# Item adapters by GpSimd row gathers and TensorE transposes instead of 64 one-hot products

## The chip, the cores and the metric

The program runs on one core of a Trainium2 chip. Its engines are TensorE (PE in the profile; its weight loads are the row PEld), VectorE (DVE), ScalarE (ACT), GpSimd (POOL) and SyncE (SP); ACT, POOL and SP also issue DMAs, written ACTq, POOLq and SPq in a timeline. The metric is the device time in microseconds (us) of one execution. Lower is better.

## The reference

Two layers are applied to 4096 tokens of 256 features (64 items of 64 tokens):

```
# layer 0: adapter, chosen by the item's domain_id (16 adapters)
hidden = gelu(x @ down_W.T + down_b)                    # 256 -> 64
hidden = hidden @ expert_W[id].T + expert_b[id] + domain_emb[id]   # 64 -> 64, one matrix per item
x      = layernorm(hidden @ up_W.T + up_b + x) * gamma + beta      # 64 -> 256
# layer 1: layer norm, norm over the item's 64 tokens, style from subject_id, then experts
h      = itemnorm(layernorm(x)) * softplus(gamma[item]) + beta[item]
gates, idx = top_2(softmax(h @ router_w))               # 8 experts
y      = sum over the two: gate * (relu(h @ W1[e] + b1[e]) @ W2[e] + b2[e])   # 256 -> 1024 -> 256
out    = x + y
```

An id outside 0 to 15 leaves `hidden` as it is: row 16 of the table `adapter_w` is an identity matrix for that. Each of its 17 rows is one 64x64 matrix, 4096 numbers.

## The kernel before, in words

The tokens go in 8 groups of 512 (8 items each). Python loops unroll iterations `i` = 0 to 8; in iteration `i` the adapter works on group `i`, the two norms on group `i-1`, routing on group `i-2` and the scatter of its rows on group `i-3`. Each engine has its own program in a fixed order, and semaphores tie them. Afterwards 39 tiles of routed rows (256 or 128 rows) go through the experts on TensorE, one after another, and GpSimd adds their results to the output.

**Preparing the item matrices.** `wsel` holds one transposed 64x64 matrix per item, 64 of them side by side on 64 partitions. In iteration 0, `item_rows` makes the item's bias and embedding, then the two down products run, and then `select` multiplies pieces of `table` by the one-hot matrix `hot_w`: 32 products of fp32, each written as two passes in the profile, in 4 batches of 8. ScalarE and VectorE each copy half of a batch to `wsel` (`copy_selected`). Only then can the first adapter product (`wsel` by `act`) start.

**The expert weights.** 32 chunks of 128x1024 numbers are loaded into a ring of 4 `stage` slots by SP, cut to a high half by ScalarE (`cut_high`, which writes `w_high`) and to the rest by VectorE (`cut_low`, which writes `w_low`). `CUTS` says how many chunks each iteration cuts: 8 in the first, 3 in each later one. The load of chunk `q` waits until the low half of chunk `q-4` is cut:

```
for q, slot, turn in chunks(i)[some]:
    wait(sp, w_low_ready, q - STAGES + 1)
    sp.dma_start(stage[:, slot], expert_w[q])...
```

In ScalarE's program of an iteration all of the iteration's chunks come before `item_norm` (group `i-2`) and `layer_norm` (group `i-1`). In VectorE's program `cut_low` comes after `norm_shift`, the last step ahead of `layer_norm`, and before the routing steps (`best_two` and what follows).

**GpSimd.** In each iteration it computes two reciprocal roots for group `i-1` (`rstd`), those of the items of group `i-2` (`item_rstd`), and issues 8 indirect DMAs that scatter the rows of group `i-3`.

**Names for the timeline.** L663 transposes x; L628 to L630 item rows; L675 the item's addition; L680 down; L640 `select`; L692 the adapter products; L700 and L701 up and the residual; L892 and L899 ScalarE's copy of the transposed x and gelu; L1133 and L1138 moments; L552 the reciprocal root; L1110 the third style step; L1160 `norm_shift`; L930 `layer_norm`; L730 the transposes of its result; L1223 the first routing step (`best_two`); L910 `item_norm`; L885 `cut_high`; L1216 `cut_low`; L561 scatters; L592 adds into the output; L808 and L824 the expert products.

## Time and profile before

| | |
|---|---|
| time, median of 3 | 609.42 us (607.57 to 610.88) |
| the profiled execution's own time | 613.87 us |
| its span | 612.0 us |
| busy PE, DVE, ACT, POOL | 538.7, 379.6, 277.1, 241.0 us |
| clock granted to TensorE, mean | 0.917 of full speed |

The profile is of one execution, so sums of its durations stand against 613.87 us, not against the median. The first 190 us or so are the unrolled groups, the rest the expert tiles. A timeline row gives start, duration, engine, line and operation, shapes, count, and in brackets how long the engine had been idle and what ended that. A product of fp32 shows as two MATMUL records.

### The profile page before, as it was taken

How to read it: one execution, taken by the hardware profiler on the slowest of the kernel's cores; microseconds unless marked ns; L12 is line 12 of the kernel's file. 1: busy time of each engine (PE TensorE's matmuls, PEld its weight loads, DVE VectorE, ACT ScalarE, POOL GpSimd, SP SyncE). 2: the span in 40 equal slices, each digit the busy share in tenths (PEclk: the TensorE clock that was granted, in tenths of full speed). 3: DMA queues.
4: the chain of work that ended last, by engine and by line, in shares of the span. 5: the costliest groups of instructions: out<-in, count | busy, mean ns of one | idle time of the engine just before them, and what ended most of it. 6: DMA issues, size and time to landing. Idle time of an engine off the chain costs nothing.

```text
span 612.0 us, 15656 instructions
## 1 busy us (share of the span) xinstructions
PE 538.7 (88%) x4402; PEld 449.5 (73%) x4403; DVE 379.6 (62%) x1233; ACT 277.1 (45%) x628; POOL 241.0 (39%) x208
## 2 busy tenths in 40 slices
PE   5988886988718995989999999999999999999992
PEld 3755654656515785868888888888888888898781
DVE  2575989988885864528766464645455554645542
ACT  3547766657732552222544343425243434334431
POOL 2000478888874055352333232424232332324222
PEclk7678889778859797999999999999999999999997
DMA  9455446575434224442466353553434252424312
GB/s 241 148 184 173 134 132 216 180 237 191 151 144 129 47 45 97 52 88 37 74 90 96 53 87 52 47 59 43 60 40 64 35 69 35 60 26 54 41 25 25
DMA packets 78092, 57.54 MB, mean 94 GB/s; under 512 B 51347, under 2 KB 71700, under 8 KB 77908
## 3 DMA queue, kind: packets, MB, share of 16 engines
q1 hardware_dynamic: 63698, 38.37, 25.1%
q0 software_dynamic: 13296, 17.83, 18.2%
q10 hardware_dynamic: 1058, 0.85, 0.7%
q8 instruction: 20, 0.33, 0.2%
q14 instruction: 20, 0.16, 0.1%
HBM read 23.18 MB, written 24.55 MB: 78 GB/s over the span
## 4 chain that ended last, share of the span: by engine, by line
PE 57%; POOL 18%; issue 9%; DVE 7%; DMA 4%; another core or an unknown queue 2%; ACT 2%; SPq 1%; DVEq 0%; ACTq 0%; POOLq 0%
PE banks L824 25%; PE banks L808 25%; POOL queues L561 10%; POOL rsT L569 3%; POOL rs L552 2%; PE banks L640 2%; DMA out<-hT,token 2%; POOL out L592 2%; DVE stats L1133 1%; PE banks L700 1%; DMA uw<-up_b 1%; PE banks L701 1%; PE banks L680 1%; DVE stage L1451 1%
## 5 line engine op out<-in xcount | busy, mean ns | idle before, releaser
L592 POOL DMA_INDIRECT out<-hT,token x71 | 114.5, 1612 | 246.7 <-ACT hT L1014 206.9
L808 PE MATMUL banks<-nb,w_high 128*128 128x256 f16 (+1 forms) x1248 | 195.2, 264 | 2.9 <-DMA nb<-queues 2.3
L824 PE MATMUL banks<-w_high,stage 128*128 x1136 | 191.3, 275 | 3.7 <-issue 2.0
L808 PE MATMUL banks<-nb,w_low 128*128 128x256 f16 (+1 forms) x624 | 162.6, 263 | 0.9 <-issue 0.8
L824 PE MATMUL banks<-w_low,stage 128*128 x568 | 155.9, 274 | 0.0
L998 ACT ACTIVATE xb<-banks,feat 128x256 f32<-128x256 f32 (+1 forms) x312 | 119.7, 454 | 55.3 <-PE banks L808 35.4
L808 PEld LDWEIGHTS banks<-nb,w_high 128*128 x1248 | 114.2, 98 | 21.9 <-issue 5.4
L824 PEld LDWEIGHTS banks<-w_high,stage 128*128 128x128 f16 x1136 | 110.9, 99 | 19.9 <-issue 6.3
L1014 ACT ACTIVATE hT<-act,gate 128x256 f32<-128x256 f32 x71 | 32.6, 501 | 188.0 <-DVE act L1478 184.7
L1451 DVE CAST stage<-xb 128x512 f16<-128x512 f32 (+1 forms) x156 | 66.7, 427 | 61.5 <-ACT xb L998 31.1
L1453 DVE TENSOR_TENSOR stage<-xb,stage 128x512 f16<-128x512 f32 (+1 forms) x156 | 100.7, 646 | 5.3
L561 POOL DMA_INDIRECT queues<-h_rows,slot x64 | 74.9, 1170 | 25.3 <-issue 17.5
L1478 DVE SCALAR_TENSOR_TENSOR act<-banks,rb 128x256 f32<-128x256 f32 x71 | 27.2, 420 | 92.5 <-PE banks L824 88.7
L808 PEld LDWEIGHTS banks<-nb,w_low 128*128 x624 | 60.9, 98 | 6.8 <-issue 0.7
L824 PEld LDWEIGHTS banks<-w_low,stage 128*128 128x128 f16 x568 | 56.0, 99 | 7.4 <-issue 0.6
L1216 DVE SCALAR_TENSOR_TENSOR w_low<-stage,w_high 128x1024 f16<-128x1024 f32 x32 | 37.6, 1222 | 2.8 <-ACT w_high L885 2.8
L569 POOL TENSOR_TENSOR rsT<-varT,minus_half 128x8 f32<-128x8 f32 x16 | 26.6, 1677 | 24.9 <-DVE varT L1176 24.8
L885 ACT ACTIVATE w_high<-stage 128x1024 f16<-128x1024 f32 x32 | 33.4, 1054 | 5.3 <-DMA stage<-expert_w 3.4
L700 PE MATMUL banks<-uw,dom 65*128 65x256 f32 x64 | 26.9, 512 | 4.8 <-ACT dom L904 4.8
L550 POOL TENSOR_SCALAR rs<-mv 128x4 f32<-128x4 f32 x16 | 4.9, 305 | 65.9 <-DVE mv L1138 65.6
L701 PE MATMUL banks<-xb,ident 128*128 128x256 f32 x64 | 25.9, 497 | 0.0
L930 ACT ACTIVATE nb<-rb,shift,rs 128x256 f32<-128x256 f32 x32 | 16.6, 589 | 13.6 <-DVE shift L1160 13.6
(186 smaller groups left out, 525.5 us busy)
## 6 DMA issues: line engine op xcount, KB each, us to landing
stage<-expert_w SPq DMA_DIRECT2D x32, 512.0 KB
xb<-x SPq DMA_DIRECT2D x8, 512.0 KB
out<-rb SPq DMA_DIRECT2D x8, 512.0 KB
queues<-pad_row SPq DMA_DIRECT2D x9, 260.0 KB
out<-hT,token POOLq DMA_INDIRECT x71
queues<-h_rows,slot POOLq DMA_INDIRECT x64
rb<-exp_b SPq DMA_DIRECT2D x1, 1024.0 KB, 5.2
nb<-queues SPq DMA_TRANSPOSE x39
```

The source lines that it names most:

```text
L561: nc.gpsimd.indirect_dma_start(out=queues, out_offset=bass.IndirectOffsetOnAxis(ap=slot[:, i.par, t, k:k + 1], axis=0), in_=h_rows[:, i.pa ...
L569: nc.gpsimd.tensor_tensor(rsT[:, of_c], varT[:, of_c], minus_half[:, of_c], ALU.pow).then_inc(rsT_ready, 1)
L592: nc.gpsimd.indirect_dma_start(out=out, out_offset=bass.IndirectOffsetOnAxis(ap=token[:, i.par, s:s + 1], axis=0), in_=yg[:, i.par, s, :], ...
L700: nc.tensor.matmul(ps_u[:, t, :], dom[:, t * P:(t + 1) * P], uw[:], start=True, stop=False)
L808: last = nc.tensor.matmul(ps_in(i, c), w[:, at], features(i)[:, v, k, :], start=(n == 0), stop=(n == 3 * DC - 1))
L824: last = nc.tensor.matmul(ps_out(i.par)[:, s, :], v[:, i.par, c, s * P:(s + 1) * P], w[:, at], start=(n == 0), stop=(n == 3 * FC - 1))
L885: nc.scalar.activation(w_high[:, bass.ds(q * CHUNK, CHUNK)], stage[:, slot], ACT.Copy, scale=WSCALE).then_inc(w_high_ready, 1)
L998: last = nc.scalar.activation(hid[:, c, 0:i.rows], ps_in(i, c), ACT.Relu, scale=1.0 / WSCALE, bias=feat[:, bass.ds(e * FC + (B1 + c), 1)])
L1014: nc.scalar.activation(yg[:, i.par, s, :], yb[:, s, :], ACT.Copy, scale=gate[:, i.par, s:s + 1]).then_inc(gated, 1)
L1216: V.scalar_tensor_tensor(w_low[:, w], stage[:, slot], WSCALE, w_high[:, w], ALU.mult, ALU.subtract).then_inc(w_low_ready, 1)
L1451: V.tensor_copy(hid_high[:, i.par, s, r], hid[:, s, r]).then_inc(split_high, 1)
L1453: V.tensor_tensor(hid_low[:, i.par, s, r], hid[:, s, r], hid_high[:, i.par, s, r], ALU.subtract).then_inc(split_low, 1)
```

## The change

The item matrices come from memory already picked. `adapter_w` is read as a table of 17x64 rows of 64 numbers. `row_no` holds for each partition and pair of items a row number, and one indirect DMA on GpSimd's queue (`gather`) fetches 128 rows, which are the two matrices of a pair, into `wrows`. Four such gathers make a group of 8 items; 32 make all. Sixteen (groups 0 to 3) are issued before anything else of the loop, and eight each at the end of iterations 1 and 2. TensorE turns a group's four pairs by four transposes (`turn_rows`), ScalarE copies them to `wsel` by one instruction (`copy_adapters`). `turn_rows(i+1)` stands behind the up products of iteration `i`.

Besides, the down products of group 0 come ahead of `item_rows`; the loads of ids and of the small tables move from SP's queue to ScalarE's; the gelu table is loaded before them; and `CUTS` becomes 4, 5, 5, 3, 3, 3, 3, 3, 3, since four chunks no longer fit beside the products that went.

```diff
-CUTS = [8, 3, 3, 3, 3, 3, 3, 3, 3]
+CUTS = [4, 5, 5, 3, 3, 3, 3, 3, 3]
+GATHERS = GROUP // T // 2
...
+                def gather(g):
+                    for n in range(g * GATHERS, (g + 1) * GATHERS):
+                        nc.gpsimd.indirect_dma_start(
+                            out=wrows[:, n * A:(n + 1) * A], out_offset=None, in_=table_rows,
+                            in_offset=bass.IndirectOffsetOnAxis(ap=row_no[:, n:n + 1], axis=0)).then_inc(rows_loaded[g], 16)
+                pool.wait_ge(rows_known, 2)
+                for g in range(4):
+                    gather(g)
...
+                    if i.g == 1 or i.g == 2:
+                        gather(2 * i.g + 2)
+                        gather(2 * i.g + 3)
...
-                def select():
-                    pe.wait_ge(table_loaded, 32)
-                    for b in range(SELECTS):
...
-                        for k in range(8):
-                            q = b * 8 + k
-                            last = nc.tensor.matmul(banks[:, 4 + b % 2, k * ITEMS:(k + 1) * ITEMS],
-                                                    table[:, q * 2 * A:(q + 1) * 2 * A], hot_w, start=True, stop=True)
+                def turn_rows(g):
+                    pe.wait_ge(rows_loaded[g], GATHERS * 16)
+                    wait(pe, adapters_copied, g)
+                    if g == 2:
+                        pe.wait_ge(net_ready, 5)
+                    wait(pe, low_ready, g - 3)
+                    for k in range(GATHERS):
+                        n = g * GATHERS + k
+                        last = nc.tensor.transpose(banks[0:A, 4, k * PAIR:(k + 1) * PAIR], wrows[:, n * A:(n + 1) * A],
+                                                   ident[:])
+                    last.then_inc(rows_turned, 1)
                 def style_layer(k):
+                    pe.wait_ge(adapters_copied, 2)
...
+                def copy_adapters(g):
+                    sc.wait_ge(rows_turned, g + 1)
+                    nc.scalar.activation(wsel[:, g * GI * A:(g + 1) * GI * A], banks[0:A, 4, :],
+                                         ACT.Copy).then_inc(adapters_copied, 1)
                 def body(i):
...
                     if i.g == 0:
+                        activate(s1)
+                        copy_adapters(0)
                         cut_high(i, slice(0, 1))
-                        activate(s1)
-                        for b in range(SELECTS):
-                            cut_high(i, slice(b + 1, b + 2))
-                            copy_selected(b)
                         adapted(s1)
-                        cut_high(i, slice(SELECTS + 1, None))
+                        cut_high(i, slice(1, None))
+                        copy_adapters(1)
                         return
...
+                    if 1 < i.g < GROUPS - 1:
+                        copy_adapters(i.g + 1)
                     if s2 is not None:
                         layer_norm(s2)
...
+                    if i.g == 1:
+                        copy_adapters(2)
```

TensorE's program at the start of iteration 0, before; bracketed names are the semaphores it waits for:

```order
L663 MATMUL banks<-ident,xb 128x128 x7
L628 MATMUL banks<-w_high 64x64 [waits hot_ready,early_loaded]
L629 MATMUL banks<-w_high 64x64
L630 MATMUL banks<-w_high 64x64
L675 MATMUL banks<-ident,item_add 64x512 [waits net_ready,dom_row]
L680 MATMUL banks<-xT,dw 64x512 [waits xT_ready] x2
L640 MATMUL banks<-w_high,w_low 128x64 [waits table_loaded]
L640 MATMUL banks<-w_high,w_low 128x64 x15
L640 MATMUL banks<-w_high,w_low 128x64 [waits select_copied1,select_copied0]
L640 MATMUL banks<-w_high,w_low 128x64 x7
```

The same place in the changed kernel, as far as the first adapter products (L718):

```order
L685 MATMUL banks<-ident,xb 128x128 x7
L703 MATMUL banks<-xT,dw 64x512 [waits xT_ready,down_loaded]
L703 MATMUL banks<-xT,dw 64x512 [waits xT_ready]
L647 MATMUL banks<-w_high 64x64 [waits hot_ready,early_loaded]
L648 MATMUL banks<-w_high 64x64
L649 MATMUL banks<-w_high 64x64
L661 MATMUL banks<-ident,w_low 64x128 [waits rows_loaded0]
L661 MATMUL banks<-ident,w_low 64x128 x3
L693 MATMUL banks<-ident,item_add 64x512 [waits net_ready,dom_row]
L718 MATMUL banks<-act,w_low 64x64 [waits act_ready,adapters_copied]
```

The down products moved ahead of the item rows, and four transposes stand where `select` was.

ScalarE's program in iteration 2, before, from the gelu of group 2 (L899) to the layer norm of group 1 (L930):

```order
L899 ACTIVATE act<-banks,ab 64x512 [waits down_done]
L885 ACTIVATE w_high<-stage 128x1024 [waits stage_loaded0]
L904 ACTIVATE dom<-banks 64x512 [waits up_done,adapt_done]
L885 ACTIVATE w_high<-stage 128x1024 [waits stage_loaded1]
L910 ACTIVATE hT<-hT,aff_c,aff_a 128x64 [waits aff_ready0]
L910 ACTIVATE hT<-hT,aff_c,aff_a 128x64 x7
L930 ACTIVATE nb<-rb,shift,rs 128x256 [waits nT_done,shift1_ready]
```

The same stretch in the changed kernel (gelu L928, item norm L939, layer norm L959):

```order
L928 ACTIVATE act<-banks,ab 64x512 [waits down_done]
L914 ACTIVATE w_high<-stage 128x1024 [waits stage_loaded2]
L933 ACTIVATE dom<-banks 64x512 [waits up_done,adapt_done]
L914 ACTIVATE w_high<-stage 128x1024 [waits stage_loaded3]
L914 ACTIVATE w_high<-stage 128x1024 [waits stage_loaded0]
L914 ACTIVATE w_high<-stage 128x1024 [waits stage_loaded1]
L939 ACTIVATE hT<-hT,aff_c,aff_a 128x64 [waits aff_ready0]
L939 ACTIVATE hT<-hT,aff_c,aff_a 128x64 x7
L979 ACTIVATE w_low<-banks 64x512 [waits rows_turned]
L959 ACTIVATE nb<-rb,shift,rs 128x256 [waits nT_done,shift1_ready]
```

Two more chunks, the last of them in the slot that the iteration's first chunk used (`stage_loaded1`), and the copy of the item matrices now stand ahead of the two norms.

GpSimd's program behind its constants, in the changed kernel (before, only the L550 and L552 rows stood there, as L555 and L557 here):

```order
L580 DMA w_low<-adapter_w,row_no 128x64 [waits rows_known]
L580 DMA w_low<-adapter_w,row_no 128x64 x15
L555 TENSOR_SCALAR rs<-mv 128x4 [waits mv0_ready]
L557 TENSOR_TENSOR rs<-rs,minus_half 128x4 [waits ve0_ready]
L555 TENSOR_SCALAR rs<-mv 128x4 [waits mv1_ready]
L557 TENSOR_TENSOR rs<-rs,minus_half 128x4 [waits ve1_ready]
L580 DMA w_low<-adapter_w,row_no 128x64 x8
```

Sixteen gathers are ahead of the first reciprocal root, and eight behind those of iteration 1.

## Rows read from the trace of the kernel before

**Rows 1.** The page's chain that ended last, shares by line.

```profile
PE banks L824 25%; PE banks L808 25%; POOL queues L561 10%; POOL rsT L569 3%; POOL rs L552 2%; PE banks L640 2%; DMA out<-hT,token 2%; POOL out L592 2%; DVE stats L1133 1%; PE banks L700 1%; DMA uw<-up_b 1%; PE banks L701 1%; PE banks L680 1%; DVE stage L1451 1%
```

**Rows 2.** Waits of POOL from 76 to 190: total, times, longest.

```profile
POOL rs L550 <- DVE mv L1138: 9.5, 2, 8.6
```

**Rows 3.** Timeline of POOL: the root that ends the wait, then scatters.

```profile
78.87 0.23 POOL L550 TENSOR_SCALAR rs<-mv 128x4 f32<-128x4 f32 x1 [8.62 <-DVE mv L1138]
...
107.68 2.13 POOL L561 DMA_INDIRECT queues<-h_rows,slot  x1 [0.20 <-issue]
110.12 1.86 POOL L561 DMA_INDIRECT queues<-h_rows,slot  x1 [0.30 <-issue]
112.28 0.96 POOL L561 DMA_INDIRECT queues<-h_rows,slot  x1 [0.30 <-issue]
```

**Rows 4.** Timeline of the start, until TensorE waits for its first tables.

```profile
6.18 1.28 ACT L892 ACT_TABLE_LOAD   x1 [6.05 <-issue]
...
7.29 1.18 PE L663 MATMUL banks<-ident,xb 128*128 128x128 f32 x8 [1.95 <-DMA xb<-x]
```

**Rows 5.** DMA issues: queue, count, KB, us from issue to landing.

```profile
out<-hT SPq DMA_DIRECT2D x1, 128.0 KB, 3.5
...
w_high<-subject_ids SPq DMA_DIRECT2D x1, 8.0 KB, 7.2
```

**Rows 6.** Timeline, iteration 0 and into iteration 1.

```profile
13.45 1.94 PE L675 MATMUL banks<-ident,item_add 128*64 128x512 f32 x2 [0.53 <-DVE w_high L1089]
...
15.18 3.45 PE L680 MATMUL banks<-xT,dw 128*64 128x512 f32 x4
...
18.57 11.04 PE L640 MATMUL banks<-w_high,w_low 17*128 17x64 f32 x64
...
31.05 1.93 PE L692 MATMUL banks<-act,w_low 64*64 64x64 f32 x16 [1.44 <-DVE w_low L1092]
...
33.02 0.59 ACT L904 ACTIVATE dom<-banks 64x512 f32<-64x512 f32 x1 [2.07 <-PE banks L692]
...
33.66 1.22 PE L700 MATMUL banks<-uw,dom 65*128 65x256 f32 x2 [0.68 <-ACT dom L904]
...
42.22 1.04 POOL L552 TENSOR_TENSOR rs<-rs,minus_half 128x4 f32<-128x4 f32 x1
```

**Rows 7.** Timeline, iteration 1 to the start of iteration 2.

```profile
45.41 0.27 DVE L1110 TENSOR_SCALAR w_high<-banks,ab 64x64 f32<-64x64 f32 x1
...
48.88 0.16 DVE L1160 SCALAR_TENSOR_TENSOR shift<-mv,rs 128x4 f32<-128x4 f32 x1 [1.47 <-POOL rs L552]
48.96 3.49 DVE L1216 SCALAR_TENSOR_TENSOR w_low<-stage,w_high 128x1024 f16<-128x1024 f32 x3
49.08 2.07 ACT L930 ACTIVATE nb<-rb,shift,rs 128x256 f32<-128x256 f32 x4 [0.36 <-DVE shift L1160]
...
53.36 1.03 PE L730 MATMUL banks<-ident,nb 128*128 128x128 f32 x8
...
58.87 1.06 ACT L892 ACTIVATE xT<-banks 128x512 f32<-128x512 f32 x2
```

**Rows 8.** Timeline, iteration 2 to the start of iteration 3.

```profile
67.35 2.76 ACT L910 ACTIVATE hT<-hT,aff_c,aff_a 128x64 f32<-128x64 f32 x8 [0.85 <-DVE aff_c L1193]
...
70.28 0.16 DVE L1160 SCALAR_TENSOR_TENSOR shift<-mv,rs 128x4 f32<-128x4 f32 x1 [0.33 <-POOL rs L552]
...
73.77 0.36 DVE L1223 MAX8 top<-lg 128x8 f32<-128x8 f32 x4
...
76.95 1.42 DVE L1133 BATCH_NORM_STATS2 stats<-banks 128x6 f32<-128x256 f32 x4
```

**Rows 9.** SP's issue of a 512 KB load, from the timeline.

```profile
39.95 0.38 SPq L434 DMA_DIRECT2D xb<-x  x1
```

**Rows 10.** Windows: stretch, busy time of each engine, clock, DMA share, GB/s.

```profile
43.00:43.50 0.50, 0.50 (x3) 0.20 (x2) 0.50 (x2) 0.00 (x0) 0.26 (x1) 1.00 0.25 88
```

**Rows 11.** The page's group of the adds into the output: busy, mean ns.

```profile
L592 POOL DMA_INDIRECT out<-hT,token x71 | 114.5, 1612 | 246.7 <-ACT hT L1014 206.9
```

More of the change, by code:

```diff
@@ L234, in scr @@
             return scratch[0:rows, at[0] - cols:at[0]]
-        idf = scr(NONE_ROW + 1, ITEMS)
+        idf = scr(P, ITEMS)
         sidf = scr(SUBJECTS, ITEMS)
-        idc = scr(NONE_ROW + 1, ITEMS)
+        idc = scr(P, ITEMS)
+        none = scr(P, ITEMS)
         hot_w = scr(NONE_ROW + 1, ITEMS)
@@ L442, in _ @@
                 load_x(At(0, 0))
[L443 to L446 removed]
+                for dst, src in ((dw[:], down_w), (ab[:, 0:1], down_b)):
+                    sp.dma_start(dst, src).then_inc(down_loaded, 16)
+                for dst, src in ((uw[0:A], up_w), (uw[A:A + 1], up_b)):
                     sp.dma_start(dst, src).then_inc(early_loaded, 16)
@@ L667, in adapter, with add_item_rows @@
                 def adapter(i):
-                    if isinstance(i.g, int) and i.g == 0:
-                        item_rows()
-                        pe.wait_ge(dom_row, 2)
-                        pe.wait_ge(net_ready, 2)
-                    wait_apart(pe, dom_row, (dom_ready, i.g))
-                    wait(pe, place_ready, i.g - 2)
-                    nc.tensor.matmul(ps_dom, item_add[:], bcast(ident[:, bass.ds(i.g * GI, GI)], 2, [P, GI, T]),
-                                     start=True, stop=False)
+                    def add_item_rows():
+                        wait_apart(pe, dom_row, (dom_ready, i.g))
+                        wait(pe, place_ready, i.g - 2)
+                        nc.tensor.matmul(ps_dom, item_add[:], bcast(ident[:, bass.ds(i.g * GI, GI)], 2, [P, GI, T]),
+                                         start=True, stop=False)
+                    if i.g == 0:
+                        pe.wait_ge(down_loaded, 16 * N_DOWN)
+                    else:
+                        add_item_rows()
                     wait(pe, logits_copied, i.g - 2)
@@ L682, in adapter @@
                     if i.g == 0:
-                        select()
-                        for w in range(2):
-                            pe.wait_ge(select_copied[w], SELECTS)
+                        item_rows()
+                        turn_rows(0)
+                        pe.wait_ge(dom_row, 2)
+                        pe.wait_ge(net_ready, 2)
+                        add_item_rows()
                     if i.g == 1:
                         style_layer(3)
+                    pe.wait_ge(adapters_copied, i.g + 1)
                     pe.wait_ge(act_ready, i.g + 1)
@@ L1353, in body @@
                     if i.g == 0:
-                        cut_low(i, slice(0, 1))
-                        for b in range(SELECTS):
-                            copy_selected(b)
-                            cut_low(i, slice(b + 1, b + 2))
+                        cut_low(i, slice(0, 2))
                         row_constants()
-                        cut_low(i, slice(SELECTS + 1, None))
+                        cut_low(i, slice(2, None))
                         return
```

80 lines of the change are left out of this document (40 added, 40 removed).

## Prediction

> **What bounds the kernel now.** I read the page's chain of waits first. Half of it is the two expert products, L824 and L808, 25% each [rows 1]: the expert tiles run on TensorE one after another, the change leaves them alone, and they only start as early as the groups let them. The next share is GpSimd: scatters 10%, item roots 3%, roots 2%. The removed products, L640, hold 2%, about 12 us. So the question is how much of 12 us gets through to where GpSimd becomes the bound.
>
> The waits of GpSimd answer where that is. Between 76 and 190 it waits for data in two places, 9.5 us in all, of which 8.6 is one wait [rows 2]. The timeline puts it at the start of iteration 3, where the root of group 2 begins at 78.87 [rows 3]. From there GpSimd works nearly without a gap until the groups end. Whatever moves that root moves the end by as much; whatever does not reach it is lost. I therefore follow one chain to it: first adapter products, up, `norm_shift` of group 0 (48.88 [rows 7]), gelu and norms of iteration 1, `norm_shift` of group 1 (70.28 [rows 8]), routing of group 0 on VectorE, moments of group 2 (76.95 [rows 8]), root at 78.87.
>
> **Iteration 0.** The ids now stand first in ScalarE's queue, issued by about 1.3, instead of behind x. A load lands 3.5 to 7.2 us after its issue [rows 5], so at 4.8 to 8.5; I take 6.6. VectorE then does six small steps; one like them takes 0.16 and stands about 0.2 from the next (L1160 [rows 7]), so 1.3 us: row numbers at 7.9. The first four gathers I price by the scatters, since none is in the trace: 0.96 us and 0.30 to the next, 1.26 [rows 3]. The fourth starts 3.8 us later and lands another 3.5 us on, the shortest landing of [rows 5], since gathers have a queue of their own: with 0.1 for the wait, rows at 15.3. Nothing else is later. ScalarE issues 14 loads where it issued 10 before 6.18 [rows 4], 0.55 each, and loads its table, 1.28, first: free at 9.7. Its copy of x and the down products (3.45 [rows 6]) end at 13.8, the item rows at 14.6.
>
> From 15.3: four transposes of 0.15 [rows 4] are 0.6, and I take twice that, 1.2, should TensorE's clock be down; the item's addition 1.94, beside which ScalarE copies the matrices (0.59, by the like copy L904); adapter products 1.93; `dom` 0.59 and 0.1 [rows 6]. Up starts at 21.1 against 33.66 [rows 6], 12.5 us earlier. Of L640's 11.04 us [rows 6] and the batch copies around it nothing is left.
>
> Then 1.6 us go back. Ahead of group 1's transposes TensorE now turns the rows of group 1 (0.6 to 1.2) and the first style product waits for ScalarE's copy of them (0.6). Before, the third style step was 11.75 us behind the start of up (33.66 to 45.41 [rows 6, 7]) and `norm_shift` 3.47 behind it. Now: 21.1 + 11.75 + 1.6 + 3.47 = 37.9. Lead 11.0 us.
>
> GpSimd must not be later than that. Sixteen gathers are 20.2 us, and each `cut_low` beside them costs: two scatters beside three chunks (the like of 3.49 us [rows 7]) took 2.13 and 1.86 instead of 0.96 each, 2.07 together [rows 3], 0.69 a chunk, for four chunks 2.7. That makes 31.0, the first root done at 32.3 against 43.26 (42.22 + 1.04 [rows 6]): 11.0 earlier as well.
>
> Here the Trainium skill speaks against the change. Its page "SBUF — State Buffer", in "SBUF: two separate sides", says that descriptors for a GpSimd DMA cannot be written at all while VectorE holds the port they share. The trace shows 2.07 us lost beside 3.49 us of VectorE, 0.6 of it. By the page four chunks would cost their whole 4.7 instead of 2.7.
>
> **Iteration 1: the fifth chunk.** The ring has four slots. The load of chunk 8 waits for `cut_low` of chunk 4, which is the first step behind `norm_shift`, and ScalarE's `cut_high` of chunk 8 stands ahead of `layer_norm`. Before, no load of an iteration waited for a cut of the same iteration, and `layer_norm` ran 0.2 us behind the shift [rows 7]. Now, counted from the shift: `cut_low` done at 1.3 (0.16 and a third of 3.49 [rows 7]); the load of 512 KB, issued at 39.95 in the trace and gone from the queues by about 43.4, 3.4 us [rows 9, 10], and so, with 0.1 for the wait, lands at 4.8; `cut_high` ends at 5.9 (I take 1.05, a little under the 1.16 of `cut_low`). `layer_norm` starts 5.7 late. Not all of it counts: before, it ended at 51.15 and TensorE, busy with up, took its result only at 53.36 [rows 7], 2.2 later. So 5.7 - 2.2 = 3.5, and with the copy of group 2's matrices, 0.65, 4.2. Iteration 2 starts 10.0 + 4.2 behind the shift (10.0 is 48.88 to 58.87 [rows 7]).
>
> **Iteration 2: the same, with more behind it.** Chunk 13 waits for the cut of chunk 9. ScalarE is held until 5.9 behind the shift, and now `item_norm` of group 0 waits too, which before ran from 67.35, 2.9 ahead of the shift, for 2.76 [rows 8]. Behind 5.9 come `item_norm` 2.76, the copy 0.65, `layer_norm` 2.07 (TensorE makes the logits beside them) and the copy of the logits, some 0.2: VectorE has them at 11.6. From there its steps take 3.2 to the moments of group 2 (73.77 to 76.95 [rows 8]): 14.8. Before it was 6.7 (70.28 to 76.95 [rows 8]). Loss 8.1 us.
>
> The eight gathers of each iteration hide behind this: 10.1 us and 3.4 for five chunks end 13.6 behind the shift, and the next root needs GpSimd 16.8 behind it.
>
> **Sum.** -11.0 + 4.2 + 8.1 = +1.3 us. Against the profiled execution, 613.87, that is 615.2; against the median of the runs, which is 4.5 below, 610.7. From iteration 3 on chunks are three again and GpSimd is the bound; one copy (0.6) and four transposes (0.6) an iteration lie beside scatters. The table's two loads, 272 KB, go and 32 gathers of 32 KB come, 1.0 MB, most of them while the queues are half idle: nothing.
>
> Bounds: the lead is 9.1 (ids at 8.5) to 12.8 (ids at 4.8); each of the two waits for a load may be 1 us shorter or longer than 3.5, so the losses together are 10.3 to 14.3. The ends of both are seldom met at once: the forecast's own range is 607 to 614.
>
> **Rivals.**
>
> *The fifth chunk costs nothing.* If the load of chunks 8 and 13 is there when ScalarE comes, the gathers on GpSimd are what is left of the losses: they end 13.6 behind the shift where the next root was needed at some 12.6 (iteration 1, +1.0) and at 8.6 (iteration 2, 70.28 to 78.87 [rows 3, 8]; +5.0). -11.0 + 6.0 = -5.0: 604.4, faster. For it: nothing waits for a chunk of these iterations now. Against it: five chunks, four slots, and the place of the wait in SP's program.
>
> *A gather costs more than a scatter.* The only other indirect DMA of the trace, the add into the output, takes 1.61 us on GpSimd [rows 11]. Sixteen at 1.61 + 0.30 are 30.6, the root is done at 40.0, the lead shrinks to 3.3, and the end is 12.3 - 3.3 = +9.0: 618.4. It decides as soon as a gather takes more than 1.0. Against: scatter and gather both name 128 rows, and the add also meets longer work of VectorE.
>
> *GpSimd is shut out entirely beside `cut_low`.* With all of 1.16 a chunk for gathers instead of 0.69, four chunks put the root and the shift of group 0 1.9 later: 1.3 + 1.9 = +3.2, 612.6. The page of the Trainium skill named above would have this.
>
> *The change does not do what it says*: the first adapter products still start near 31, held by something else, the table for ids or SP's queue. Then only the losses stay, +12.3: 621.7.
>
> **How the numbers follow.** Forecast 0.50, the free fifth chunk 0.20, dear gathers 0.12, the shut-out 0.10, no gain 0.03, and 0.05 to what I have not seen. Runs of this kernel differ by about 0.5%, 3 us, so under 606.4 is faster and over 612.5 slower. Faster: the second case 0.20 and a tail of the first 0.05, with little else 0.25. Same: 0.37 of the first, 0.06 of the shut-out and some of the rest, 0.44. Slower: 0.31. The range of 8 in 10 goes from 604, to take in the second case, to 617, halfway to the dear gathers.
>
> **What would show it.** Right: four transposes near 15 and up near 21; `norm_shift` of group 0 near 38; a wait of ScalarE for `stage` of 3 to 4 us ahead of `layer_norm` in iteration 1 and ahead of `item_norm` in iteration 2; the root of iteration 3 at 79 to 82, with GpSimd gapless behind it. Wrong: no such wait, or gathers far from 0.96, or a root of iteration 3 before 76.

## Result and the profile after

| | before | after |
|---|---|---|
| time, median | 609.31 us (607.57 to 610.88, 10 runs) | 615.61 us (612.08 to 619.94, 10 runs) |
| ratio to before | | 1.0112 (95%: 1.0081 to 1.0143) |
| the profiled execution's own time | 613.87 us | 618.03 us |
| its span | 612.0 us | 616.1 us |
| busy PE, DVE, ACT, POOL | 538.7, 379.6, 277.1, 241.0 us | 532.4, 375.4, 274.7, 276.6 us |
| clock granted to TensorE, mean | 0.917 | 0.927 |

The change made the kernel 1.1% slower, 6.3 us by the medians and 4.2 by the profiled executions. The range of 604 to 617 holds the time, but the forecast's own 607 to 614 does not; the likeliest time, 610.7, was 5 us too low. Medians count every run and ratios leave disturbed runs out, so a ratio can be better than the quotient of its medians.

**The start is quicker, but less than forecast.** The chain of waits of the changed kernel, from the third gather to the copy of the first adapter products (start, duration, what):

```profile
10.76 0.95 POOL w_low L580
...
12.01 5.15 DMA w_low<-adapter_w,row_no
...
17.69 1.08 PE banks L661 x4
...
18.79 0.59 ACT w_low L979
19.38 0.95 ACT w_high L914
20.33 3.86 another core or an unknown queue
...
24.21 0.60 ACT dom L933
```

A gather costs GpSimd 0.95 us and 0.30 to the next, as a scatter does. The fourth, begun at 12.01, lands 5.15 us later, and the four transposes start at 17.69. At 20.33 begins a piece that the profile can't name ("another core or an unknown queue"; a timeline calls it "remote", and "issue" where it shows no wait at all). ScalarE's copy waits there for the adapter products, which the timeline of TensorE has like this:

```profile
20.59 1.43 PE L718 MATMUL banks<-act,w_low 64*64 64x64 f32 x16
24.86 1.22 PE L726 MATMUL banks<-uw,dom 65*128 65x256 f32 x2 [2.84 <-ACT dom L933]
```

By this record they end at 22.02, and the copy that waits for nothing else starts at 24.21. Before, it started 0.04 us after their end (31.05 + 1.93 against 33.02, [rows 6]). Up starts at 24.86 instead of 33.66.

**Iteration 1 gives part back.** VectorE, SP and ScalarE in the timeline behind the shift of group 0:

```profile
40.95 0.16 DVE L1195 SCALAR_TENSOR_TENSOR shift<-mv,rs 128x4 f32<-128x4 f32 x1 [1.48 <-POOL rs L557]
41.03 4.63 DVE L1250 SCALAR_TENSOR_TENSOR w_low<-stage,w_high 128x1024 f16<-128x1024 f32 x4
42.27 0.33 SPq L445 DMA_DIRECT2D stage<-expert_w  x1
45.72 1.06 ACT L914 ACTIVATE w_high<-stage 128x1024 f16<-128x1024 f32 x1 [3.90 <-DMA stage<-expert_w]
46.68 2.06 ACT L959 ACTIVATE nb<-rb,shift,rs 128x256 f32<-128x256 f32 x4
55.40 1.07 ACT L921 ACTIVATE xT<-banks 128x512 f32<-128x512 f32 x2
```

The shift comes 7.93 us earlier than before (48.88, [rows 7]). The cut of chunk 4 ends, SP issues the load of chunk 8 at 42.27, and ScalarE waits 3.90 us for it. `layer_norm` (L959) runs 5.7 us behind the shift, where before it ran 0.2 behind [rows 7]. The copy that opens iteration 2 (L921) is at 55.40 against 58.87: of 7.93 us, 3.47 are left.

**Iteration 2 gives back more than was there.** ScalarE, TensorE, VectorE and GpSimd in the timeline of iteration 2:

```profile
66.82 0.16 DVE L1195 SCALAR_TENSOR_TENSOR shift<-mv,rs 128x4 f32<-128x4 f32 x1 [0.33 <-POOL rs L557]
71.64 1.06 ACT L914 ACTIVATE w_high<-stage 128x1024 f16<-128x1024 f32 x1 [7.83 <-DMA stage<-expert_w]
72.61 2.74 ACT L939 ACTIVATE hT<-hT,aff_c,aff_a 128x64 f32<-128x64 f32 x8
75.40 3.58 PE L739 MATMUL banks<-rw,hT 128*128 128x8 f32 x16 [7.58 <-ACT hT L939]
79.25 0.37 DVE L1257 MAX8 top<-lg 128x8 f32<-128x8 f32 x4 [5.23 <-issue]
83.41 1.42 DVE L1168 BATCH_NORM_STATS2 stats<-banks 128x6 f32<-128x256 f32 x4
85.34 0.23 POOL L555 TENSOR_SCALAR rs<-mv 128x4 f32<-128x4 f32 x1 [6.63 <-DVE mv L1173]
```

The 7.83 us in ScalarE's row are the forecast wait: counted from the shift, chunk 13 is there after 4.8. Behind it stand, one after another, `item_norm` (L939), the logits (L739) and the routing (L1257). The logits ran at 1.2 GHz: the granted clock is 0.50 from 75.4 to 81, and TensorE had stood idle for 7.58 us. The root of group 2 comes at 85.34, against 78.87 before [rows 3]: 6.47 us later.

**From there to the end.** The first expert product (L808 before, L837 now) is at 203.71, against 193.15. One wait that before has no counterpart is in iteration 6 (timeline of VectorE):

```profile
152.23 0.16 DVE L1195 SCALAR_TENSOR_TENSOR shift<-mv,rs 128x4 f32<-128x4 f32 x1 [1.41 <-POOL rs L557]
155.17 3.54 DVE L1250 SCALAR_TENSOR_TENSOR w_low<-stage,w_high 128x1024 f16<-128x1024 f32 x3 [2.78 <-PE banks L661]
```

`cut_low` of chunk 23 overwrites gathered rows and so waits until TensorE has turned those of group 7. TensorE made the up products ahead of that at half clock, 0.85 us apart instead of 0.43 (granted clock 0.64 from 150 to 156). Of the 10.56 us at the first expert product, 4.1 are left at the end. Stretches of the first expert tiles, before (columns: stretch, busy time and count of PE, PEld, DVE, ACT, POOL, granted clock, DMA share, GB/s):

```profile
200.00:210.00 10.00, 8.56 (x65) 7.49 (x64) 8.49 (x34) 7.68 (x21) 0.00 (x0) 0.80 0.36 53
210.00:220.00 10.00, 10.00 (x80) 8.46 (x79) 6.18 (x27) 2.66 (x7) 4.70 (x3) 0.86 0.02 3
```

and the stretch of the same work after:

```profile
210.00:220.00 10.00, 8.55 (x77) 7.64 (x76) 8.36 (x28) 8.43 (x22) 0.00 (x0) 1.00 0.32 55
220.00:230.00 10.00, 10.00 (x101) 8.98 (x99) 7.83 (x35) 3.65 (x10) 5.02 (x3) 1.00 0.02 2
```

The profiled execution before was granted 0.80 and 0.86 in its first tiles, the one after 1.00: 80 products in 10 us against 101. So part of the difference between 10.6 and 4.1 us is the clock of one execution and not the change. The other profiles bear this out: from the first expert product to the end of the span it is 418.9 us before and 412.4 after, and between 410.9 and 420.1 in the twelve profiles below, which all have the same expert tiles. The medians, 6.3 apart, lie between.

### The profile page after: what moved, and what is told of

It reads as the page before. It is cut to its first block, busy times and chain, and to the rows that moved or that the text cites. A ratio compares the mean times of both kernels' runs of the same rounds, so it can differ in the third digit from the quotient of the medians.

```text
span 616.1 us, 15639 instructions
## 1 busy us (share of the span) xinstructions
PE 532.4 (86%) x4370; PEld 443.5 (72%) x4371; DVE 375.4 (61%) x1233; ACT 274.7 (45%) x631; POOL 276.6 (45%) x240
## 4 chain that ended last, share of the span: by engine, by line
PE 60%; POOL 12%; DVE 9%; issue 6%; DMA 5%; ACT 3%; another core or an unknown queue 3%; ACTq 0%; DVEq 0%; SPq 0%; POOLq 0%
PE banks L853 28%; PE banks L837 27%; POOL queues L566 6%; POOL rsT L574 2%; POOL rs L557 2%; DVE stats L1168 2%; PE banks L726 1%; DMA out<-hT,token 1%; DVE w_low L1250 1%; DMA stage<-expert_w 1%; PE banks L727 1%; DMA w_low<-adapter_w,row_no 1%; DMA w_high<-subject_ids 1%; ACT xb L1031 1%
## 5 line engine op out<-in xcount | busy, mean ns | idle before, releaser
L837 PE MATMUL banks<-nb,w_high 128*128 128x256 f16 (+1 forms) x1248 | 195.7, 263 | 3.3 <-DMA nb<-queues 2.7
L837 PE MATMUL banks<-nb,w_low 128*128 128x256 f16 (+1 forms) x624 | 162.6, 263 | 0.7 <-issue 0.7
L837 PEld LDWEIGHTS banks<-nb,w_high 128*128 x1248 | 114.1, 98 | 22.6 <-issue 5.6
L837 PEld LDWEIGHTS banks<-nb,w_low 128*128 x624 | 60.9, 98 | 6.6 <-issue 0.6
L580 POOL DMA_INDIRECT w_low<-adapter_w,row_no x32 | 36.8, 1150 | 12.7 <-issue 9.2
L726 PE MATMUL banks<-uw,dom 65*128 65x256 f32 x64 | 28.3, 536 | 6.9 <-ACT dom L933 6.9
L757 PE MATMUL banks<-ident,nb 128*128 128x128 f32 x64 | 11.3, 334 | 17.6 <-issue 11.7
```

What stands on the lines that cost most here:

```text
L580: nc.gpsimd.indirect_dma_start(out=wrows[:, n * A:(n + 1) * A], out_offset=None, in_=table_rows, in_offset=bass.IndirectOffsetOnAxis(ap=ro ...
L726: nc.tensor.matmul(ps_u[:, t, :], dom[:, t * P:(t + 1) * P], uw[:], start=True, stop=False)
L837: last = nc.tensor.matmul(ps_in(i, c), w[:, at], features(i)[:, v, k, :], start=(n == 0), stop=(n == 3 * DC - 1))
```

## Experiments

All times are medians, with the range and the number of runs; lines and times inside an execution are of the one that was profiled. Each group of kernels ran beside the kernel before on one chip.

### 1. The cuts alone, in the kernel before

```diff
-CUTS = [8, 3, 3, 3, 3, 3, 3, 3, 3]
+CUTS = [4, 5, 5, 3, 3, 3, 3, 3, 3]
```

> The kernel before with nothing changed but CUTS = 4, 5, 5, 3, ... Theory (the fifth chunk waits for its ring slot and holds ScalarE): no gather and no transposes here, yet ScalarE waits 3 to 4 us for stage ahead of layer_norm in iteration 1 and 6 to 8 us ahead of item_norm in iteration 2; the root of group 2 that stood at 78.9 comes at 90 to 92 (+4 and +8 to +10), and the time is 8 to 13 us above the kernel before, 617 to 622. Rival (the gathers on GpSimd are what costs, the chunks are hidden): 609 to 611, root at 79 to 80.

Measured: 624.57 us (622.99 to 626.66, 4 runs) against 609.71; ratio 1.024 (1.0184 to 1.0297). The timeline of ScalarE in iterations 1 and 2, and the root of group 2:

```profile
53.63 1.06 ACT L885 ACTIVATE w_high<-stage 128x1024 f16<-128x1024 f32 x1 [4.10 <-DMA stage<-expert_w]
79.66 1.06 ACT L885 ACTIVATE w_high<-stage 128x1024 f16<-128x1024 f32 x1 [9.11 <-DMA stage<-expert_w]
93.36 0.23 POOL L550 TENSOR_SCALAR rs<-mv 128x4 f32<-128x4 f32 x1 [18.56 <-DVE mv L1138]
```

The shift of group 0 is where it was (48.75), the root of group 2 is 14.5 us later than 78.87, and the time 14.9 us longer. The whole loss of the changed kernel, and more, is in that one line of numbers; the two losses are 4.1 and 9.9 us, where the forecast had 4.2 and 8.1. Root and time are both somewhat beyond what was expected of this run.

### 2. The changed kernel with cuts 6, 4, 4

```diff
-CUTS = [4, 5, 5, 3, 3, 3, 3, 3, 3]
+CUTS = [6, 4, 4, 3, 3, 3, 3, 3, 3]
```

> The changed kernel with CUTS = 6, 4, 4, 3, ...: never more chunks in an iteration than ring slots, but for the first, where ScalarE is idle. Theory: the two waits for stage go; what is left is GpSimd, whose eight gathers of iteration 2 end 12 us behind norm_shift where the next root is due at 8.6. Root of group 2 at 74.5 to 76 instead of 85.3, time 6 to 10 below the changed kernel, 605 to 610. Rival (the losses come from somewhere else, the new copies and transposes or a slow TensorE clock): within 2 us of the changed kernel, 613 to 618.

Measured: 609.78 us (603.13 to 616.97, 10 runs) against 609.71; ratio 0.9963 (0.9923 to 1.0003). The waits for `stage` in iterations 1 and 2 are gone. A smaller one stands in iteration 0 (timeline of ScalarE), and the last gather now ends where the root of group 2 begins (timeline of GpSimd):

```profile
32.07 1.06 ACT L914 ACTIVATE w_high<-stage 128x1024 f16<-128x1024 f32 x1 [2.47 <-DMA stage<-expert_w]
78.89 0.95 POOL L580 DMA_INDIRECT w_low<-adapter_w,row_no  x1 [0.30 <-issue]
79.86 0.25 POOL L555 TENSOR_SCALAR rs<-mv 128x4 f32<-128x4 f32 x1
```

The shift of group 0 comes at 43.24 instead of 40.95, since six chunks in iteration 0 also need a slot of the ring twice. The root of group 2 is at 79.86. Once ScalarE's wait is gone, GpSimd is what holds the root, as the rival of the free fifth chunk had it; so the root is 4 us later than expected, though the time is in its range.

### 3. Besides, gathers 20, 8, 4 instead of 16, 8, 8

```diff
-                for g in range(4):
+                for g in range(5):
                     gather(g)
...
-                    if i.g == 1 or i.g == 2:
-                        gather(2 * i.g + 2)
-                        gather(2 * i.g + 3)
+                    if i.g == 1:
+                        gather(5)
+                        gather(6)
+                    if i.g == 2:
+                        gather(7)
```

> As e2_cuts_644, and the gathers are spread by GpSimd's idle time: 20 at the start instead of 16, 8 in iteration 1, 4 in iteration 2. Theory: the root of group 2 comes 3 us earlier than in e2_cuts_644, 71.5 to 73, and the time is 2 to 3 us lower, 602 to 607. Rival (gathers were hidden in e2_cuts_644 too, VectorE is the later one): the same as e2_cuts_644 within 0.5, or 0.3 later for the four more gathers at the start.

Measured: 607.69 us (604.03 to 616.58, 10 runs) against 609.71; ratio 0.9971 (0.9932 to 1.0009). Root of group 2 at 74.69, 4.2 us earlier than before, in a profiled execution of 605.93. By the ratio it is no different from experiment 2: the 5.2 us between the two roots (79.86 and 74.69) do not show in the time.

### 4. Besides, chunk 23 cut in iteration 7

```diff
+CUT_ORDER = list(range(23)) + [24, 25, 26, 27, 28, 23, 29, 30, 31]
...
-                    for q, slot, turn in chunks(i)[some]:
-                        wait(sp, w_low_ready, q - STAGES + 1)
+                    for q, at_turn, slot, turn in chunks(i)[some]:
+                        wait(sp, w_low_ready, at_turn - STAGES + 1)
```

> As e3_spread, and chunk 23, whose place in w_low holds the gathered rows of groups 6 and 7, is cut in iteration 7 instead of first in iteration 6, so that VectorE does not wait for the last transposes of rows. Theory: the wait of w_low for TensorE in iteration 6 (2.8 us in the changed kernel) goes and takes 1.5 to 2 us off, 600 to 605. Rival (GpSimd, which ran ahead there, hides it): the same as e3_spread within 0.5.

Measured: 611.42 us (606.84 to 617.74, 10 runs) against 609.71; ratio 1.0004 (0.996 to 1.0048). No gain. There was little to give: the wait in iteration 6 that it takes away is in the profile of experiment 2 (2.2 us), but not in that of experiment 3, to which it was added, nor in those of experiments 5 to 10. Why it comes in some executions was not tried; in the changed kernel TensorE was late with the up products. What this profile shows instead is a late start: shift of group 0 at 48.03, with TensorE's granted clock at 0.50 from 10 to 30 and unnamed waits in front of the copy of the adapter products (2.8 us) and of the moments (2.21 us, at 36.68). The same code as in experiment 3 up to there had 44.16, with a clock of 0.61.

### 5. TensorE busy ahead of the logits of iteration 2

```diff
                     elif s3 is not None:
+                        if i.g == 2:
...
+                            for _ in range(26):
+                                nc.tensor.matmul(banks[:, 5, :], w_high[:, 0:P], w_high[:, 0:512], start=True, stop=True)
                         route_and_back(s3)
```

In a second kernel the 26 are 39. The products are read by nothing.

> The changed kernel with 26 products without use on TensorE ahead of the logits of iteration 2, where TensorE stood idle for 7.6 us and then worked at half clock (logits 3.58 us instead of 1.85, transposes 1.95 and 1.91 instead of 1.05). Theory: 1.7 us of the 9.9 lost in iteration 2 are that clock; the root of group 2 comes 1.5 to 2 us earlier than 85.3, the time is 613.5 to 614. Rival: the whole 9.9 us are the wait of ScalarE, the clock is nothing: the root stays at 85, the time at 615.6.

> The changed kernel with 39 instead of 26 products without use ahead of the logits of iteration 2: with 26, TensorE was idle again for 2.8 us and the logits took 3.58 us at half clock as before. 39 last until about 75, where the logits start. Theory: the logits take 1.85 and the transposes 1.05 each, the root of group 2 comes 18.5 - 1.8 = 16.7 us behind the shift of group 1 instead of 18.5, and the time is 1.8 us less than that of the changed kernel, 613.8. Rival: with the clock up the result comes no earlier (ScalarE's layer norm and copies hold it), 18.5 stays.

Measured: with 26, 614.79 us (613.92 to 618.46, 4 runs) against 608.65, ratio 1.011 (1.0034 to 1.0186). They ended 2.78 us ahead of the logits, which again took 3.58 us (granted clock 0.50 from 75 to 79), so this run can't tell what a full clock is worth. With 39, 619.54 us (618.71 to 623.39, 4 runs) against 611.06, ratio 1.0165 (1.0118 to 1.0213). The timeline with 39, TensorE and then ScalarE and GpSimd:

```profile
67.65 8.58 PE L808 MATMUL banks<-w_high 128*128 128x512 f16 x39
76.06 1.92 PE L739 MATMUL banks<-rw,hT 128*128 128x8 f32 x16
...
80.61 0.20 ACT L951 ACTIVATE lg<-banks 128x32 f32<-128x32 f32 x1 [2.20 <-remote]
85.97 0.23 POOL L555 TENSOR_SCALAR rs<-mv 128x4 f32<-128x4 f32 x1 [6.63 <-DVE mv L1178]
```

The logits do take 1.92 us now, and end at 77.98 by the record. But ScalarE's copy, which waits for them, starts only at 80.61, behind another unnamed piece. The root is 18.54 us behind the shift of group 1 (67.43), where it was 18.52 (66.82 to 85.34). So half clock is what made the logits 1.7 us longer in the changed kernel, and in experiment 1 as well (3.58 there too, without any gather). That a full clock would give time back isn't shown: the root is as far behind as before, which was the rival, and the time is above the 613.8 expected.

### 6. First chunk loads held until the first rows have landed

```diff
                 for dst, src in ((uw[0:A], up_w), (uw[A:A + 1], up_b)):
                     sp.dma_start(dst, src).then_inc(early_loaded, 16)
+                sp.wait_ge(rows_loaded[0], GATHERS * 16)
                 load_weights(At(0, 0), slice(0, 2))
                 load_x(At(0, 1))
```

> The changed kernel with SP's loads of the first weight chunks and of x of group 1 held until the first four gathers have landed. Theory A: the fourth gather took 5.15 us to land, not 3.5, because those loads filled the DMA engines; it now lands in about 3.5 and the transposes start 1.5 us earlier, near 16.2. Theory B: 5.15 us is what four gathers of 128 short rows take, and the transposes stay near 17.7. In both, the wait of 2 us between the adapter products and the copy of their result shows whether it goes with the loads (they are in flight then, so it should stay or grow) . Time 614 to 618, since the chunks come later.

Measured: 614.49 us (610.36 to 621.03, 10 runs) against 608.65; ratio 1.0083 (1.0039 to 1.0126). The chain of waits:

```profile
12.55 2.29 DMA w_low<-adapter_w,row_no
14.93 1.06 PE banks L662 x4
...
17.89 1.90 PE banks L719 x16
19.79 2.16 issue
```

The fourth gather lands in 2.29 us instead of 5.15: theory A. In the second kernel of experiment 10, with the same hold, it lands in 2.47 us, and in 4.5 to 5.3 us in the second kernel of experiment 5 and in the profiles of experiments 7 to 9, without the hold. What was held are the first four chunks and x of group 1, so the two aren't told apart. The transposes start 2.8 us earlier. Behind them stand the piece of 2.16 us and, ahead of the first style product, one of 2.91 us on TensorE, for which the profile names no releaser, and the shift of group 0 comes at 42.84: the gain of the landing did not arrive.

### 7. Eight gathers at the start, eight behind the first adapter products

```diff
-                for g in range(4):
+                for g in range(2):
                     gather(g)
+                pool.wait_ge(dom_ready, 1)
+                for g in range(2, 4):
+                    gather(g)
```

> The changed kernel with 8 gathers at the start; the other 8 of the first sixteen only once ScalarE has copied the first adapter products. Theory C: the 2 us that pass between the end of the adapter products in the trace (22.0) and the copy that waits for them (24.2) come from the gathers then in flight; with fewer the copy starts by 22.6, the shift of group 0 at 39 to 40. Theory D: they belong to TensorE itself, whose product ends are only modelled in the trace; the copy stays near 24.2. GpSimd then finishes its sixteen gathers near 35 and the root of group 0 at 36 to 37 instead of 33, so the shift may not come earlier in either. Time 613 to 617.

Measured: 618.16 us (615.59 to 619.77, 4 runs) against 608.65; ratio 1.0135 (1.006 to 1.021). The chain of waits:

```profile
20.66 1.91 PE banks L721 x16
22.57 0.02 issue
22.59 0.60 ACT dom L936
```

The copy starts 0.02 us behind the products, 22.59, so the recorded end of products is right here and theory D is out. It is what theory C expected, and it came again with nine gathers in the first kernel of experiment 10. Up starts at 23.23, 1.6 us earlier than in the changed kernel. The shift gains only 0.7 of it (40.29), since the first root now starts straight behind the sixteenth gather, at 33.78. The root of group 2 is at 85.58, and the time is above the 613 to 617 expected.

### 8. TensorE busy in the start

```diff
                     if i.g == 0:
+                        busy(5)
                         pe.wait_ge(down_loaded, 16 * N_DOWN)
...
                         item_rows()
+                        busy(12)
                         turn_rows(0)
```

`busy(n)` makes n products of the identity matrix with itself into a bank that nothing reads. The rest is that of experiment 3.

> The kernel with cuts 6, 4, 4 and gathers 20, 8, 4, with 17 products without use on TensorE while it waits in the start (5 ahead of the down products, 12 ahead of the first transposes of gathered rows). Theory: its start is slow and uneven from run to run because TensorE stands idle for the gathers and then runs at half clock (down products 3.65 us instead of 1.9, up in 0.85 steps instead of 0.43); kept busy, down takes about 1.9, up about 4 instead of 6, and the shift of group 0 comes at 38 to 40 instead of 44.2; 3 us less than 607.7, about 604.5. Rival: the granted clock does not follow these products (the kernel before is at half clock too while it selects without a pause), and nothing changes.

Measured: 613.55 us (603.24 to 619.1, 10 runs) against 608.65; ratio 0.9973 (0.99 to 1.0046). The down products took 1.90 us instead of 3.65, as expected, and it was worth nothing: they were not what the rows waited for. Behind them the clock was not kept. The 12 products ended at 14.9, TensorE stood idle for 3.07 us until the rows came, and its granted clock was 0.50 from 18 to 30: the transposes took 1.06 us and the up products came 0.85 us apart, as in the changed kernel. The copy of the adapter products started at 25.39, 2.5 us behind their recorded end, with 20 gathers in flight or to come, and the shift of group 0 came at 46.99. So the forecast of this run failed, but what a full clock would be worth for the transposes and up stays untested.

### 9. Four chunks in each of the first five iterations

```diff
-CUTS = [4, 5, 5, 3, 3, 3, 3, 3, 3]
+CUTS = [4, 4, 4, 4, 4, 3, 3, 3, 3]
```

> The changed kernel with cuts 4, 4, 4, 4, 4, 3, ... : no load of an iteration waits for a cut of the same iteration. Theory: the waits of ScalarE of 3.9 and 7.8 us for stage vanish; the fourth chunk that iterations 1 to 4 have over the 3 of before costs 0.7 to 1.2 us of GpSimd each; shift of group 0 at 41, of group 1 at 62 to 63, root of group 2 at 73 to 75, so the gain of the gathers arrives: 615.6 - 11 + 1.5 = 606. Rival: the eight gathers of each iteration then end behind the next root and take over: root of group 2 at 78 or later, 609 or more.

Measured: 614.65 us (607.45 to 619.34, 11 runs) against 611.06; ratio 1.0031 (0.9996 to 1.0066). No wait for `stage` is left between 40 and 100. The timeline of GpSimd:

```profile
76.08 0.95 POOL L580 DMA_INDIRECT w_low<-adapter_w,row_no  x1 [0.30 <-issue]
77.05 0.25 POOL L555 TENSOR_SCALAR rs<-mv 128x4 f32<-128x4 f32 x1
```

The rival was right: the root of group 2 starts the moment the eighth gather of iteration 2 ends, 77.05, only 1.8 us ahead of before. This one line takes 0.8% off the changed kernel and makes it no different from the one before, by the ratio. The cuts have a price of their own: iterations 3 and 4, where GpSimd is the bound, now have a fourth chunk each. From shift to shift they take 19.8 us (85.95, 105.74, 125.52), where those of the kernel before take 18.6 (88.91, 107.52, 126.17). The first expert product is at 196.25, 3.1 us later than before, in spite of the earlier root.

### 10. Those cuts, and the gathers in pieces of 9, 6, 10 and 7

```diff
-                for g in range(4):
-                    gather(g)
+                gather(0, 9)
+                pool.wait_ge(dom_ready, 1)
+                gather(9, 15)
...
-                    if i.g == 1 or i.g == 2:
-                        gather(2 * i.g + 2)
-                        gather(2 * i.g + 3)
+                    if i.g == 1:
+                        gather(15, 25)
+                    if i.g == 2:
+                        gather(25, 32)
```

`gather(start, stop)` counts single gathers here. A second kernel adds the held loads of experiment 6.

> The same cuts, and the gathers in pieces: 9 at the start, 6 once the first adapter products are copied, 10 in iteration 1, 7 in iteration 2. Theory: no time passes between the adapter products and their copy (as with 8 at the start, 22.6), and no root waits behind a gather: shift of group 0 at 38.5 to 39.5, of group 1 at 60 to 61, root of group 2 at 71 to 73, time 602 to 604. Rival: the start is not what counts, the time is that of the run with these cuts alone within 1 us.

> The version with cuts 4, 4, 4, 4, 4, 3, ... and the gathers in pieces of 9, 6, 10 and 7, with SP's loads of the first chunks and of x of group 1 held until the first four gathers have landed. Where only the hold was added to the changed kernel, the transposes began at 14.93 instead of 17.69. Theory: here too they begin near 15.5 instead of 18.3, up near 20.5 instead of 23.1, and the later chunks still come in time: shift of group 0 at 35.5 to 36.5, the time 1 to 2 us less than 604.1, 602 to 603. Rival: GpSimd's gathers up to the first roots are what is left, or the chunks come too late and hold VectorE's cuts beside gathers: no gain, 604 to 606.

Measured: 604.08 us (602.46 to 610.03, 5 runs) against 611.06, ratio 0.9898 (0.9855 to 0.9941); with the held loads 604.97 us (599.01 to 609.0, 12 runs) against 610.05, ratio 0.9899 (0.9865 to 0.9933). Both are 1.0% faster than the kernel before. The hold adds nothing that the ratios show. The timelines of ScalarE, VectorE and GpSimd without the hold:

```profile
22.47 0.59 ACT L934 ACTIVATE dom<-banks 64x512 f32<-64x512 f32 x1 [1.53 <-PE banks L719]
37.69 0.16 DVE L1196 SCALAR_TENSOR_TENSOR shift<-mv,rs 128x4 f32<-128x4 f32 x1 [1.48 <-POOL rs L557]
59.10 0.16 DVE L1196 SCALAR_TENSOR_TENSOR shift<-mv,rs 128x4 f32<-128x4 f32 x1 [0.33 <-POOL rs L557]
69.77 0.25 POOL L555 TENSOR_SCALAR rs<-mv 128x4 f32<-128x4 f32 x1
```

The lead at the shift of group 0 is 11.2 us (48.88 to 37.69), what the forecast had, and the root of group 2 comes 9.1 us earlier than before. But the root still begins where the seventh gather of iteration 2 ends (68.80 + 0.94), so the expectation that no root waits behind a gather did not hold. The hold brings the first transposes to 15.05, and the shift of group 0 to 36.88. Of the 9.1 us at that root, 5.1 are left at the first expert product (188.05 against 193.15). The fourth chunks of iterations 3 and 4 take 2.3 of the difference (19.7 and 19.8 us from shift to shift against 18.6); most of the rest is in iterations 5 and 6.

## Why the forecast was right and where it was not

The mechanism was the forecast one; the sum was 3 us short in the profiled executions (+1.3 against +4.2) and 5 by the medians. At the root of group 2, where the sum was worked out, it was 5.2 short (+1.3 against +6.47). That the time is in the range is in part luck: the sum's own range ended at 614, and 617 was there for dear gathers, which did not come. In the forecast's own words the outcome is "slower" (over 612.5), to which it gave 0.31, against 0.44 for "same".

- **What bounds the kernel** held. What moved the root of group 2 far moved the time the same way: +14.5 gave +14.9 (experiment 1), -9.1 and -9.3 gave some -6 (experiment 10, ratio 0.99). It is looser than "as much": the changed kernel's +6.47 became +10.56 at the first tile and +4.1 at the end, +9.0 gave +5.8 in experiment 6 and +6.7 gave +9.5 in experiment 7. From the root to the first expert product the fourteen profiles take 114.2 to 119.2 us.
- **The price of a gather**, 0.96 and 0.30, was right (0.95 and 0.30; 1.20 the first). The rival of dear gathers is out. GpSimd was done with sixteen at 29.1, 1.9 us sooner than forecast, and waited for moments until 33.80.
- **GpSimd beside `cut_low`.** In iteration 1 the two gathers that met four chunks took 2.12 and 1.83, and one that met the fifth 1.95; in iteration 2 one beside the fifth lost nothing (timelines of GpSimd and VectorE, changed kernel):

```profile
41.09 2.12 POOL L580 DMA_INDIRECT w_low<-adapter_w,row_no  x1 [0.18 <-issue]
43.52 1.83 POOL L580 DMA_INDIRECT w_low<-adapter_w,row_no  x1 [0.30 <-issue]
...
46.80 1.23 DVE L1250 SCALAR_TENSOR_TENSOR w_low<-stage,w_high 128x1024 f16<-128x1024 f32 x1 [1.15 <-ACT w_high L914]
46.90 1.95 POOL L580 DMA_INDIRECT w_low<-adapter_w,row_no  x1 [0.30 <-issue]
...
72.73 1.29 DVE L1250 SCALAR_TENSOR_TENSOR w_low<-stage,w_high 128x1024 f16<-128x1024 f32 x1 [1.21 <-ACT w_high L914]
72.77 0.95 POOL L580 DMA_INDIRECT w_low<-adapter_w,row_no  x1 [0.30 <-issue]
```

  In iteration 1 that is 3.05 us lost beside 5.86 us of VectorE, 0.52 of it, where 0.6 was taken from [rows 3]. But the share is no constant: in iteration 2 it is 2.04 beside 5.91 (0.35), and in iteration 0, where the forecast had 2.7 us for four chunks, 1.03 beside 4.80 (0.21). What is alike is the end: the gather at 46.90 ended 0.82 us behind the end of the cut that it met, and one at 20.82 (1.60 us) 0.84 behind the end of its cut, 21.58. The Trainium skill, page "SBUF — State Buffer", section "SBUF: two separate sides", has descriptors shut out while VectorE runs an operation in a mode that takes the shared port; it doesn't name the operation of `cut_low` there. The rows just given look like such a wait until the running cut is over; those that met a cut and lost nothing (72.77, and one at 28.14) do not, so it isn't settled. The rival's price, 1.16 us lost for every chunk, is out in all three iterations, and GpSimd was not what the root of group 0 waited for.
- **The lead, 11.0 forecast, was 7.93.** Two terms of iteration 0 failed. First, "lands another 3.5 us on, the shortest landing": it was 5.15, and experiment 6 shows that the 2.9 us above 2.29 come from the loads of chunks and x in the queues at the same time; their own queue did not shield the gathers. The bounds of the lead moved the landing of the ids, but not this one. Second, a wait that no term had, 2.2 us between the adapter products and their copy; it was gone in experiment 7, with half the gathers ahead of it. Against these 3.8 us (up at 24.86 instead of 21.1), 0.7 came back between up and the shift.
- **The fifth chunk in iteration 1, 4.2 forecast, cost 4.46**; alone it cost 4.1 (experiment 1). The load took 3.45 us from issue to ScalarE's start, as taken from [rows 9, 10].
- **The same in iteration 2, 8.1 forecast, cost 9.9**, here and in experiment 1. ScalarE came free where forecast, 5.8 behind the shift. The excess stands where TensorE was granted half its clock, which the sum took as full. The logits were to be made beside ScalarE's copy and `layer_norm`; they took 3.58 us instead of 1.85, and VectorE had them 12.4 us behind the shift, not 11.6. The transposes that follow (L748) ran at the same half clock, and VectorE waited 0.88 us for ScalarE's copy of them: its steps to the moments took 4.16 us, not 3.2. Experiment 5, which had the logits at full clock, did not get this back, so the clock is not shown to be the whole of it.
- **The free fifth chunk** was the wrong rival to give 0.20: nothing in the order allowed the load to be early. But its second half, that gathers then hold the root, is what experiments 2 and 9 ran into.
- **"From iteration 3 on ... GpSimd is the bound"** missed the wait of chunk 23 for the turned rows in iteration 6. It is in two of the profiles with gathers (this one and experiment 2) and not in the others, so it is no steady part of the time. The root of iteration 3, forecast at 79 to 82, came at 85.34.

Taken together: a gain of 11 us in the first 40 us was real and could be had in full (11.2 in experiment 10). The changed kernel lost it, and more, by the five chunks of iterations 1 and 2. With that mended, the eight gathers of iteration 2 hold the root instead (experiments 2 and 9). With the cuts spread four a time and the gathers in smaller pieces, the same idea is 1.0% faster.

**Still open.** What the unnamed pieces are: ScalarE's copy of the adapter products starts 1.0 to 2.8 us behind their recorded end in the start of the changed kernel and of experiments 2 to 6, 8 and 9, and the copy of the logits 2.6 us behind them in experiment 5. Experiment 7 and the first kernel of experiment 10, with eight and nine gathers ahead, do not have it; the second kernel of experiment 10, also with nine, has 1.4 us. There the ninth gather started 0.4 us ahead of the products' end, and 3.5 us or more ahead in the other two. That fits a wait for gathers in flight, but gathers are not needed for such pieces: the kernel before has one ahead of ScalarE's copy of the transposed x at 132.86 (2.10 us) and one ahead of a `cut_high` at 171.90 (1.93 us), and experiment 1, which has no gathers, one of 1.58 us at 169.82. The page lists queues of kind "instruction" among the DMA queues:

```profile
q8 instruction: 20, 0.33, 0.2%
```

An engine whose next instructions come late behind gathers would look like this. That is only argued; the page of the kernel before has the same line, and no run separates this from other causes.

## What to carry to other kernels

When loads go through a ring of n slots and their consumer stands ahead of other work on its engine, don't give a stretch more than n pieces without a look at the n+1st: it waits for a free slot and a whole transfer, and all that is queued behind it waits too. Nor is a piece within the ring free: moved into a stretch where another engine is the bound, it can slow that engine (experiment 9). A step that becomes faster at the start must be followed through every later engine to the one that bounds the kernel, and work moved onto that engine belongs in its idle times, in pieces that fit them. Time a new transfer with the traffic that will be beside it, not with the shortest landing in the trace.

## What the runs showed of the hardware

- The fourth of four gathers of 128 rows of 256 bytes landed 5.15 us after its start beside 512 KB loads, and 2.29 us without (experiment 6; 2.47 in experiment 10), though gathers have a queue of their own.
- A gather that started 0.10 us behind a `cut_low` of 1.23 us took 1.95 us and ended 0.82 us after it; one alone takes 0.95. Beside a row of four cuts one took 2.12 and the next 1.83 us; another, inside two cuts (28.14), took 0.96.
- TensorE idle for 7.58 us came back at half its 2.4 GHz (granted clock 0.50): 3.58 us instead of 1.85 for sixteen small products, and the same 3.58 behind 2.78 idle us. Kept busy until the start it took 1.92 (experiment 5), and what waited for the result started no earlier.
